# A two-layer transformer kernel: the expert-attention stage issues its jobs in another fixed order, and takes high bits from SBUF

### Which function is being tuned?

```python
# here B=4, S=512, E=256, 8 experts, H=16 heads of Dh=16
def expert_step(acc, params):
    qw, qb_, kw, kb_, vw, vb_, ow, ob_, g = params
    q = (x @ qw.T + qb_).reshape(B, S, H, Dh).transpose(0, 2, 1, 3)
    k = (x @ kw.T + kb_).reshape(B, S, H, Dh).transpose(0, 2, 1, 3)
    v = (x @ vw.T + vb_).reshape(B, S, H, Dh).transpose(0, 2, 1, 3)
    scores = jnp.einsum('bhqd,bhkd->bhqk', q, k) * scale
    p = jax.nn.softmax(scores, axis=-1)
    o = jnp.einsum('bhqk,bhkd->bhqd', p, v)
    o = o.transpose(0, 2, 1, 3).reshape(B, S, E) @ ow.T + ob_
    return (acc + o * g[..., None], None)
out, _ = jax.lax.scan(expert_step, jnp.zeros_like(x), (qW, qb, kW, kb, vW, vb, oW, ob, gates))
```

### Which lines change?

The table of gaps becomes one flat list. Jobs of one tile shape stand together. The copies and other follow-up work of the other engines (`project_taken`, `project_high`, `max_taken`, `added_up`, ...) have places of their own in the list, apart from the matmuls they follow. ScalarE reads a projection from PSUM once (`raw`) and takes the high part from `raw` in SBUF. GpSimd and SyncE keep their functions, at new places. The three score slots go round by order in the list.

```diff
-PLAN = {
-    0: (("values", -1, 13), ("turn_out", -1, 2),),
...
-    25: (("values", 0, 3), ("evacuate", 0, 0), ("row_max", 0, 1),),
...
-    38: (("project", 2, 1, 0), ("project", 2, 1, 1),),
-    40: (("project", 2, 1, 2), ("project", 2, 1, 3),),
-    43: (("values", 0, 8), ("project", 2, 2, 0),),
-    44: (("project", 2, 2, 1),),
-    46: (("project", 2, 2, 2),),
-    47: (("project", 2, 2, 3),),
...
-    53: (("row_max", 1, 0),),
...
-    61: (("project", 2, 3, 2), ("project", 2, 3, 3),),
-    62: (("values", 0, 12),),
-}
+PLAN = (
+    ("attend", 0, 5), ("project_v", 1, 0, 0), ("project_v", 1, 0, 1), ("project_v", 1, 0, 2), ("project_v", 1, 0, 3),
+    ("max_split", 0, 1),
+    ("maxima", 1, 4), ("values_taken", 1, 0), ("attend", 0, 6),
+    ("maxima", 1, 5), ("project", 2, 2, 0), ("project", 2, 2, 1), ("project", 2, 2, 2), ("project", 2, 2, 3),
+    ("maxima", 1, 6), ("attend", 0, 7), ("values", 0, 0), ("project_taken", 2, 2),
+    ("maxima", 1, 7), ("attend", 0, 8), ("project_high", 2, 1),
+    ("maxima", 1, 8), ("values", 0, 1),
+    ("maxima", 1, 9), ("out_normed", -1, 3), ("attend", 0, 9), ("turn_out", -1, 3), ("attend", 0, 10), ("values", 0, 2),
+    ("maxima", 1, 10), ("attend", 0, 11),
+    ("maxima", 1, 11), ("max_taken", 0, 1), ("row_max", 0, 1), ("evacuate", 0, 0), ("values", 0, 3),
+    ("maxima", 1, 12), ("attend", 0, 12), ("turn_norm", -1, 0),
+    ("maxima", 1, 13), ("norm_taken", -1, 0), ("attend", 0, 13),
+    ("maxima", 1, 14), ("values", 0, 4), ("attend", 0, 14),
+    ("maxima", 1, 15), ("attend", 0, 15), ("out_normed", 0, 0), ("turn_out", 0, 0), ("attend", 0, 16),
+    ("maxima", 1, 16), ("values", 0, 5),
+    ("maxima", 1, 17), ("attend", 0, 17), ("project_high", 2, 2),
+    ("maxima", 1, 18), ("project", 2, 3, 0), ("project", 2, 3, 1), ("project", 2, 3, 2), ("project", 2, 3, 3),
+    ("maxima", 1, 19), ("project_taken", 2, 3), ("attend", 0, 18), ("project_high", 2, 3),
+    ("maxima", 1, 20), ("values", 0, 6), ("norm_taken", -1, 1), ("turn_norm", -1, 1), ("max_split", 1, 0),
+    ("attend", 0, 19),
+    ("maxima", 1, 21), ("max_taken", 1, 0), ("values", 0, 7), ("row_max", 1, 0), ("attend", 0, 20), ("attend", 0, 21),
...
+    ("maxima", 1, 31), ("attend", 0, 29), ("values", 0, 13), ("attend", 0, 30),
+    ("maxima", 2, 0), ("attend", 0, 31), ("project", 3, 1, 0), ("project", 3, 1, 1), ("project", 3, 1, 2),
+    ("project", 3, 1, 3), ("project_taken", 3, 1), ("values", 0, 14), ("attend", 1, 0), ("attend", 1, 1),
+    ("project_high", 3, 0),
+    ("maxima", 2, 1), ("add", -1, 1, 0), ("added_up", -1, 1), ("add", -1, 1, 1), ("add", -1, 1, 2), ("add", -1, 1, 3),
...
+)
 # SyncE
+            def project_high(r, m, a):
                 if a % 2:
                     move_split(r, m, a // 2)
...
-            Rounds(sp, {"row_max": move_max, "project": project, "project_v": project_v, "add": add})
+            Rounds(sp, {"max_taken": move_max, "project_taken": project_taken, "project_high": project_high, "values_taken": values_taken,
+                        "added_up": added_up})
 # ScalarE
+            def project_taken(r, m, a):
                 r.wait(misc_made, misc_count, m, "project", a)
-                if m >= 1:
-
-                    r.wait(qk_moved[a // 2], moved_count, m - 1)
+
+                r.wait(low_ready, lambda m: project_count(m, a) - 2, m)
                 w = a % 2
                 bias = wqk[:, 4 * KC * P + w * KC + a // 2:4 * KC * P + w * KC + a // 2 + 1]
-                nc.scalar.activation(parts[:, a, 0, :], SH, ACT.Identity, bias=bias).then_inc(high_ready, 1)
-                r.wait(low_ready, lambda m: project_count(m, a) - 2, m)
                 nc.scalar.activation(raw[:, a % 2, :], SH, ACT.Identity, bias=bias).then_inc(raw_ready, 1)
+            def project_high(r, m, a):
+                r.wait(raw_ready, project_count, m, a)
+                if m >= 1:
+
+                    r.wait(qk_moved[a // 2], moved_count, m - 1)
+                nc.scalar.copy(parts[:, a, 0, :], raw[:, a % 2, :]).then_inc(high_ready, 1)
 # GpSimd
+            def project_taken(r, m, a):
                 r.wait(raw_ready, project_count, m, a)
+                r.wait(high_ready, project_count, m, a)
                 if m >= 2 and a % 2:
 
                     r.wait(scores, step_count, m - 2, STEPS // KC * (a // 2 + 1) - 1)
```

More of the change, by code:

```diff
@@ L696 @@
 PICKS = 6
-PLAN = {
-    0: (("values", -1, 13), ("turn_out", -1, 2),),
[L701 to L716, removed]
-    25: (("values", 0, 3), ("evacuate", 0, 0), ("row_max", 0, 1),),
[L718 to L727, removed]
-    38: (("project", 2, 1, 0), ("project", 2, 1, 1),),
-    40: (("project", 2, 1, 2), ("project", 2, 1, 3),),
-    43: (("values", 0, 8), ("project", 2, 2, 0),),
-    44: (("project", 2, 2, 1),),
-    46: (("project", 2, 2, 2),),
-    47: (("project", 2, 2, 3),),
-    49: (("values", 0, 9),),
-    50: (("turn_out", 0, 1),),
-    53: (("row_max", 1, 0),),
[L737 to L740, removed]
-    61: (("project", 2, 3, 2), ("project", 2, 3, 3),),
-    62: (("values", 0, 12),),
-}
@@ L746, in round_steps @@
-def round_steps(n):
[L750 to L769, removed]
-    steps = []
[L771 to L775, removed]
+PLAN = (
[20 more added lines that the diff above has]
+    ("maxima", 1, 21), ("max_taken", 1, 0), ("values", 0, 7), ("row_max", 1, 0), ("attend", 0, 20), ("attend", 0, 21),
+    ("maxima", 1, 22), ("project_v", 1, 1, 0), ("project_v", 1, 1, 1), ("project_v", 1, 1, 2), ("project_v", 1, 1, 3),
+    ("evacuate", 0, 1),
+    ("maxima", 1, 23), ("values_taken", 1, 1), ("attend", 0, 22),
+    ("maxima", 1, 24), ("values", 0, 8), ("project_taken", 3, 0), ("project", 3, 0, 0), ("project", 3, 0, 1),
+    ("project", 3, 0, 2), ("project", 3, 0, 3),
+    ("maxima", 1, 25), ("attend", 0, 23),
+    ("maxima", 1, 26), ("values", 0, 9), ("values", 0, 10),
+    ("maxima", 1, 27), ("attend", 0, 24),
+    ("maxima", 1, 28), ("add", -1, 0, 0), ("add", -1, 0, 1), ("add", -1, 0, 2), ("add", -1, 0, 3), ("added_up", -1, 0),
+    ("attend", 0, 25),
+    ("maxima", 1, 29), ("attend", 0, 26), ("values", 0, 11), ("turn_out", 0, 1),
+    ("maxima", 1, 30), ("evacuate", 0, 2), ("attend", 0, 27), ("out_normed", 0, 1), ("attend", 0, 28), ("values", 0, 12),
+    ("maxima", 1, 31), ("attend", 0, 29), ("values", 0, 13), ("attend", 0, 30),
[3 more added lines that the diff above has]
+    ("maxima", 2, 1), ("add", -1, 1, 0), ("added_up", -1, 1), ("add", -1, 1, 1), ("add", -1, 1, 2), ("add", -1, 1, 3),
+    ("attend", 1, 2),
+    ("maxima", 2, 2), ("attend", 1, 3), ("evacuate", 0, 3), ("values", 0, 15), ("turn_out", 0, 2), ("attend", 1, 4),
+    ("out_normed", 0, 2),
+    ("maxima", 2, 3),
+)
@@ new lines @@
+ROUTE_BEFORE = {}
+for b, a in enumerate((0, 1, 2, 3)):
+    ROUTE_BEFORE["project", 0, a, 0] = [("route_hidden", None, b)]
+ROUTE_BEFORE["maxima", 0, 0] = [("route_norm", None, None)]
+for b in range(B):
+    ROUTE_BEFORE["maxima", 0, 2 + 2 * b] = [("route_turn", None, b)]
+ROUTE_BEFORE["maxima", 0, 10] = [("route_logits", None, None)]
+for i in range(PICKS):
+    ROUTE_BEFORE["maxima", 0, 12 + 2 * i] = [("route_pick", None, i)]
+for b in range(B // 2):
+    ROUTE_BEFORE["maxima", 0, 24 + b] = [("route_gates", None, 2 * b + i) for i in range(2)]
@@ L776, in round_steps @@
+for j in range(T // 4):
+    ROUTE_BEFORE["maxima", 0, 26 + j] = [("route_bias", None, 2 * j + i) for i in range(2)]
+def round_steps(n):
+    steps = []
+    for kind, ahead, *arg in PLAN:
+        step = (kind, n + ahead, *arg)
+        if 0 <= n + ahead < PAIRS:
+            steps += ROUTE_BEFORE.get(step, []) + [step]
     return steps
-ROUNDS = range(-2, PAIRS + 1)
+ROUNDS = range(-3, PAIRS + 1)
 MISC = ("turn_out", "row_max", "turn_norm", "project", "add", "project_v")
@@ L783 @@
 MISC_AT = {step: i for i, step in enumerate(MISC_LIST)}
-ROUTE_LIST = [s for n in (-2, -1) for s in round_steps(n)
+ROUTE_LIST = [s for n in ROUNDS[:4] for s in round_steps(n)
               if s[0] in ("route_hidden", "route_turn", "route_logits", "route_gates", "route_bias")]
@@ L800, in score_tile @@
     return g, k, p
+SLOT_LIST = [s for n in ROUNDS for s in round_steps(n) if s[0] in ("maxima", "attend")]
+SLOTS = {s: s[2] % 2 if s[:2] == ("maxima", 0) else i % 3 for i, s in enumerate(SLOT_LIST)}
+SLOT_BEFORE, SLOT_LAST = {}, {}
+for s in SLOT_LIST:
+    SLOT_BEFORE[s] = SLOT_LAST.get(SLOTS[s])
+    SLOT_LAST[SLOTS[s]] = s
+ROUTE_OVER = next(s for s in SLOT_LIST if SLOTS[s] == 2)
 def pair_slot(kind, m, a):
-    if kind == "maxima" and m == 0:
-        return a % 2
-    return (2 * STEPS * (m - (kind == "maxima")) + 2 * a + (kind == "attend")) % 3
+    return SLOTS[kind, m, a]
 def slot_before(kind, m, a):
[L812 to L818, removed]
+    return SLOT_BEFORE[kind, m, a]
 class Rounds:
@@ L954, in move_max @@
                             .then_inc(max_moved[c], 16)
-            def project(r, m, a, i):
-                if i < PIECES - 1:
-                    return
```

(67 more changed lines are left out.)

### What does the profiler show before the change?

The page is one execution under the profiler, slowest core; times in us unless marked ns, Lnnn a source line. Parts: engine busy times, 40 slices in busy tenths (PEclk is TensorE's granted clock), DMA queues, the critical chain, the costliest instruction groups (busy, mean ns, idle before and its releaser), DMA issues. The chain is left out here.

```text
span 2596.2 us, 34647 instructions
## 1 busy us (share of the span) xinstructions
PE 2464.1 (95%) x13524; PEld 1204.3 (46%) x13524; DVE 1686.8 (65%) x2271; ACT 1563.5 (60%) x1962; POOL 244.6 (9%) x192
## 2 busy tenths in 40 slices
PE   6977999999999999999999999999999999867999
PEld 3764444444444444444444444444444443346788
DVE  5756666666767666666676677666667677377332
ACT  2421466666666666666666666666666666735543
POOL 2410000000000000000000000000000000003000
PEclk9987799999999999999999999999999999979999
DMA  1005244444343444444433434333443333010000
GB/s 64 1 24 69 37 58 62 58 55 57 59 54 51 68 54 59 54 67 54 53 50 62 55 51 54 59 55 51 54 59 50 51 50 50 2 49 1 1 17 17
DMA packets 71009, 123.04 MB, mean 47 GB/s; under 512 B 15160, under 2 KB 15552, under 8 KB 70464
## 3 DMA queue, kind: packets, MB, share of 16 engines
q1 hardware_dynamic: 70848, 120.83, 32.5%
HBM read 15.92 MB, written 2.10 MB: 7 GB/s over the span
## 5 line engine op out<-in xcount | busy, mean ns | idle before, releaser
L1256 DVE TENSOR_REDUCE experts_nmx<-ps 128x2 f32<-128x1024 f32 x1024 | 1240.2, 1223 | 547.6 <-PE ps L1062 535.5
L1195 ACT ACTIVATE experts_prob<-ps 128x1024 f32<-128x1024 f32 x1024 | 1039.6, 1027 | 536.5 <-PE ps L1074 534.3
L1092 PE MATMUL ps<-experts_prob,experts_vs 128*17 128x512 f32 x4096 | 538.7, 598 | 1.0 <-ACT experts_out_sb L1238 1.0
L1062 PE MATMUL ps<-experts_ks,experts_qs 48*128 48x512 f32 x2048 | 489.6, 474 | 17.7 <-DMA experts_ks<-experts_parts 11.3
L1074 PE MATMUL ps<-experts_qs,experts_ks 50*128 50x512 f32 x2048 | 483.0, 469 | 16.2 <-DVE experts_nmx L1256 14.8
L1074 PEld LDWEIGHTS ps<-experts_qs,experts_ks 50*128 50x128 f32 x2048 | 191.8, 184 | 357.9 <-issue 272.7
L1062 PEld LDWEIGHTS ps<-experts_ks,experts_qs 48*128 48x128 f32 x2048 | 194.4, 187 | 331.4 <-issue 272.9
L1388 POOL TENSOR_TENSOR experts_parts<-experts_raw,experts_parts 128x512 fp32r<-128x512 f32 x128 | 163.6, 1278 | 1818.6 <-ACT experts_raw L1210 1465.0
L1127 PE MATMUL ps<-main_xnT,expert_weights_wqk 128*128 128x256 f32 x1024 | 316.3, 417 | 3.4 <-ACT experts_raw L1210 3.4
L1127 PEld LDWEIGHTS ps<-main_xnT,expert_weights_wqk 128*128 128x128 f32 x1024 | 167.8, 190 | 133.6 <-issue 94.5
L1139 PE MATMUL ps<-expert_weights_wv,main_xnT 128*128 128x256 f32 x512 | 167.4, 431 | 0.0
(11 more groups left out here) (184 smaller groups left out, 1688.3 us busy)
## 6 DMA issues: line engine op xcount, KB each, us to landing
experts_qs<-experts_parts SPq DMA_DIRECT2D x384, 128.0 KB, 4.4
experts_ks<-experts_parts SPq DMA_DIRECT2D x384, 128.0 KB, 6.8
expert_weights_wqk<-in_e_qk SPq DMA_DIRECT2D x8, 514.0 KB, 3.5
experts_qs<-experts_nm SPq DMA_DIRECT2D x256, 8.0 KB
main_x<-in_x SPq DMA_DIRECT2D x4, 512.0 KB, 6.1
expert_weights_wv<-in_e_v SPq DMA_DIRECT2D x8, 256.0 KB, 7.0
expert_weights_wo<-in_e_o SPq DMA_DIRECT2D x8, 256.0 KB, 2.7
out_x<-main_x SPq DMA_DIRECT2D x4, 512.0 KB, 2.6
```

The costliest lines, as they stand in the source:

```text
L1062: last = nc.tensor.matmul(pair_of("maxima", m, a)[:, j, :], qs[m % 2][rows, slot, q * P:(q + 1) * P], ks[m % 2][rows, slot, :], start=True ...
L1092: last = nc.tensor.matmul(OUT[32 * j:32 * j + DH + 1, :], vs[m % 2][:, k, G4 * g + j, :], prob[:, k, j, :], start=k == 0, stop=k == TB - 1)
L1195: nc.scalar.activation(prob[:, k, 2 * p:2 * p + 2, :], pair_of("attend", m, a), ACT.Exp, scale=DH ** -0.5)\
L1256: nc.vector.tensor_reduce(nmx[:, q, :, slot], pair_of("maxima", m, a), AX.X, ALU.max, negate=True)\
```

### How long did it take before?

| what | value |
|---|---|
| median of 3 runs | 2601.77 us (2599.84 to 2602.79) |
| the profiled execution | 2597.95 us, span 2596.2 us |
| PE, DVE, ACT, POOL busy | 2464.1, 1686.8, 1563.5, 244.6 us |
| PE busy in 1000 to 1070 us | 69.68 of 70.00 us |
| DVE and ACT busy there | 47.91 and 45.96 us |
| SyncE's first DMA of `move_split` for c = 0, two rounds in a row | 1012.07 and 1074.92 us |
| its second batch, c = 1, in between | 1031.10 us |
| DMAs of `move_max` start | 1020.25 and 1055.93 us |
| DMA engines near full for the first batch | 1013 to 1025 us |
| granted TensorE clock, 1000 to 1140 us | 1.00 |
| granted TensorE clock, 204 to 216 us (start of the stage) | 0.50 |
| granted TensorE clock, 216 to 219, 219 to 222 us | 0.62, 1.00 |

### What happened to the run time?

New time over old: 1.337, so slower.

The kernel after the change takes 3477.4 us (median of 4 runs, 3476.34 to 3479.98), the one before 2600.8 us beside it. The ratio is 1.337, 95% interval 1.335 to 1.338. The change makes the kernel 877 us slower; the forecast was 3480 us, with a range of 3230 to 3600.

The account below looks back on a forecast made before the run. TensorE was taken to bound the stage (busy 69.68 of 70 us). A round: 56.3 + 27.7 + 10 = 94 us, 31 more; kernel 2602 + 936 - 12 = 3526 us, predicted as 3480, range 3230 to 3600.

Parts of the forecast that it names:

- The saving: TensorE's stage: 32 fewer runs of one shape at 0.2 us each, 6.4 us a round, alone giving near 2400 us.
- The waits: TensorE idle about 15 us before attend 16 and 12.7 before attend (1, 0), 27.7 us a round, in 30 rounds.
- The chain of the forecast: After attend 15 or 31: 0.6 us to GpSimd, 1.28 of its work, 14 from first issue to data landed.
- The clock: After each of two waits a round, granted clock 0.50 until some 10 us past restart, costing about 5 us.
- the forecast's own sum of 3526: Whole kernel: 2602 + 936 - 12 us, 30 rounds 31 us longer each, the last two gaining 6 each.
- The other side: Maxima come in time, splits not holding them up; saved switches decide, 2410 to 2450 us; chance of faster 0.05.

### Why was the prediction right?

**The cause.** The kernel became 877 us slower since SyncE takes its jobs in list order and blocks. In the new list it comes to the split of a later pair (twelve DMAs that lay out q and k, at attend 8 and attend 18) before the small DMAs that carry the row maxima. The split's data are there only after attend 15 and attend 31, since GpSimd writes the low part of q and k only when those steps have read the old buffer. So the maxima for the next half are issued 10 us after that step, behind 1.5 MB of split traffic, and TensorE waits at attend 16 and at the first attend step of the next pair, attend (1, 0). The new kernel shows 60 such waits, 901.9 us. With nothing changed but SyncE's place of the splits, moved to attend 15 and 31, the kernel took 2437.8 us, 1040 us less than with the change as it was made, and 167 less than the 2605.1 us of the kernel before, timed beside it. And the old order with one of its two splits put ahead of the maxima took 3185.1 us (one run) for 2605.1: the place alone does it.

**Where the 882 us between the two profiled spans lie.** The kernel with both splits late (SyncE issues them at attend 15 and 31) separates the parts, since it has the new order and none of these waits. Its PE is busy 2278.4 us, the kernel before 2464.1, the kernel after 2443.0.

| part | us |
|---|---|
| PE's busy time, new order with both splits late against the old order: 2278.4 - 2464.1 | -185.7 |
| waits for the maxima | +901.9 |
| PE's busy time for the same list, with the waits against without: 2443.0 - 2278.4 | +164.6 |
| sum | +880.8 |

The spans differ by 3477.8 - 2596.2 = 881.6 us. The two terms of busy time are a little too small in size. The kernel with both splits late has seven short waits for weights of its own, and its clock falls in some of them. The seven rounds with such a wait are together some 40 us longer than seven of 56.13 us, the waits in them are 24.8, which leaves an estimated 15 us lost to the clock. Without them the first term would be some 200 us and the third some 180.

**The saving, forecast at 6.4 us a round.** The prediction counted 32 runs of one shape less, at 0.2 us each. Measured: PE's busy time fell by 185.7 / 32 = 5.8 us a round, 0.18 us for each of the 32 runs, and a round without late weights took 56.1 us, 6.7 less than before, where 56.3 to 56.5 were forecast. It was right within a tenth. The reason given, switches of shape, fits where the time went, though no run changed the number of runs alone. The score steps, whose runs went from 42 to 24 a round, lost 74.0 us of 972.6, the projections and adds (22 fragments, now 8) 107.1 of 639.2; `values`, with 16 runs before and 15 now, went from 538.7 to 535.2. The Trainium skill, page "TensorEngine Tiling (Array Packing)", section Key Properties, says that a change of tiling mode drains TensorE. The traces do not show the drain itself, but a price that fits it: a lone score step takes 0.43 us until the next job, two together 0.67.

**The waits, forecast at 15 and 12.7 us.** Measured: 16.1 and 13.8 us in the round around 1050 us, 15.0 us on average. The chain of the forecast (0.6 us to GpSimd, 1.28 of its work, 14 from the first issue to data landed) came out as 0.68, 1.27 and 1061.11 - 1045.88 = 15.2 us. The trace of before had shown 15.2 us at the start of the stage (192.25 to 207.49 us), and the forecast took 14 without saying why. The two are not quite the same thing: there PE waited for the split itself, here for the four small DMAs behind it.

**The clock, forecast at 5 us a wait.** This term was mis-sized, by nearly half: 164.6 / 60 = 2.7 us. The one stretch of before that could be read had some 10 us of half clock after the restart. In the new kernel it lasted about 9 us after the first kind of wait (PE restarts at 1061.11, the clock is back in the window from 1070), and about 4 after the second (restart at 1110.35, clock back between 1114 and 1115). The Trainium skill, page "TensorE: Matmul & The Clock Gate", part 1, calls it a clock gate that halves TensorE's rate when the engine has been idle. The trace of the new kernel agrees: in the round around 1050 us the clock is 1.00 before both waits, 0.50 in them and for a while behind them.

**How close the number is, and why that is luck.** The mechanism decided the direction and the size: 30 us of waits a round. The last 0.1% is chance. The waits came out 71 us longer than forecast (901.9 for 30 x 27.7 = 831), the clock's term 135 us smaller (164.6 for 300), the saving 19 us smaller (185.7 for 32 x 6.4 = 205). Together that is 45 us less than the forecast's own sum of 3526. The predicted time had been set 46 us below this sum, since the clock might recover sooner; the direction was argued, the amount was not worked out from anything.

**The other side.** The strongest way to a faster kernel was named as maxima that come in time after all, at 2410 to 2450 us. That case did not occur, but its price was right: with both splits moved behind the maxima the kernel took 2437.8 us.

### What carries over to other kernels?

When a fixed list is reordered, walk it once for every engine that takes from it, the DMA-issuing one too, and ask at each entry what its wait is really bound to and what stands behind it. An entry that blocks for a late event must stand behind everything that is needed before that event. A small transfer that the main engine waits for belongs ahead of a bulk one of the same issuing engine: here 32 KB behind 1.5 MB came 11.4 us later than 32 KB ahead of it, some 7.7 of them for the twelve issues alone. And when the main engine has to wait, look at its clock as well: here each wait, 15 us on average, cost another 2.7 us of slower work behind it.

### What did the runs show of the hardware?

The time that the half clock lasts after a wait was not one number. With the new order it was about 4 us after the waits of 13.8 us and about 9 us after those of 16.1 us (restarts at 1110.35 and 1061.11 us). With the old order and one split put ahead of the maxima it was anywhere from under 5 us (restart at 1364.94) over 12 (1039.93) to 20 (533.55), after waits that all lasted 13.7 us; on average PE's busy time grew by 5.2 us a wait there, and by 2.7 in the new kernel.

With the maxima issued between SyncE's wait and the split, the waits were 4.8 and 2.4 us. The clock fell to 0.50 in the first kind (window 1040 to 1042 us) and stayed at 1.00 in the second (1010 to 1012 us). What decides between these was not tried.

Twelve DMAs of 128 KB, from SBUF to SBUF, took SyncE 7.7 us to issue and moved at 123 to 150 GB/s (1048 to 1058 us in the new kernel).
